# Query groups 1 to 3 of the first half of the tokens as three fp32r products over hi and lo parts, with another bank plan and order of work

## The diff under test

Groups 1 to 3 of the first half go the way of the second half: three fp32r products. ScalarE copies the first half's tokens as hi part (`tokens_hi`), VectorE makes the lo part (`first_lo`); both lie in the hi place of `V1` until the fourth query group is done, and `weight_hi` waits for that. Group 0 stays fp32. Each query weight's hi part is made as the lists allow after its load. The banks of queries, values and maxima change, and so do the lists of all four engines; PV of the first half goes ahead of the second half's scores. The FFN's lists, cut here, change their order only: calls of `hidden`, `down2_hi`, `down2_lo`, `turn_back`, `down1` and `spread_rstd` trade places by a few positions, with the matching ones on the other engines.

```diff
--- before.py
+++ after.py
@@ -93,6 +93,7 @@
         y = xn
         u2s = wqs[:].rearrange("p s g (f r) -> p s (g f) r", r=RANK)
         hs = (qh, ql)
+        x0s = v1s[:, 0, :].rearrange("p (s c t) -> p s c t", s=2, c=DC)
         x1b = xn
         x1t = xt
         sums = wk[:, 0, :].rearrange("p (a t) -> p a t", a=2)
@@ -108,10 +109,10 @@
         quad = stack.enter_context(nc.psum_tensor("quad", [P, J, 512], F32))
         high = [stack.enter_context(nc.psum_tensor(f"bank{i}", [P, 512], F32))[:] for i in range(J, 8)]
         bank = [quad[:, i, :] for i in range(J)] + high
-        ctx_bank, key_bank, val_bank, mean_bank = bank[5], bank[4], bank[6], bank[5]
+        ctx_bank, key_bank, val_bank, mean_bank = bank[5], bank[4], bank[7], bank[5]
         turn_bank = [bank[0:2], bank[4:6]]
-        q_bank = [[bank[6], bank[7], bank[6], bank[7]], [bank[7], bank[6], bank[7], bank[6]]]
-        max_bank = [bank[0:4], [bank[4], bank[5], bank[4], bank[5]]]
+        q_bank = [[bank[7], bank[6], bank[7], bank[6]], [bank[6], bank[7], bank[6], bank[7]]]
+        max_bank = [2 * bank[0:4], 3 * bank[4:6] + 2 * [bank[5]]]
         turned_max = [bank[0], bank[7]]
         y_bank = [[bank[4], bank[5]], [bank[5], bank[0]]]
         sum_bank = [bank[6], bank[6]]
@@ -135,7 +136,7 @@
...
-        xth_done = sem("xth_done"); xtl_done = sem("xtl_done"); wq_hi = sem("wq_hi"); wq_lo = sem("wq_lo")
+        x0_hi = sem("x0_hi"); x0_lo = sem("x0_lo"); xth_done = sem("xth_done"); xtl_done = sem("xtl_done"); wq_hi = sem("wq_hi"); wq_lo = sem("wq_lo")
...
@@ -192,7 +193,7 @@
             def warm_up(n):
                 pe.wait_ge(ident_done, 1)
                 for _ in range(n):
-                    pe.matmul(bank[7][:, 0:P], ident[:], ident[:], start=True, stop=True)
+                    pe.matmul(bank[2][:, 0:P], ident[:], ident[:], start=True, stop=True)
...
@@ -240,31 +241,35 @@
             def project_q(half, g):
                 o = q_bank[half][g]
                 n = G * half + g
-                if half == 0:
+                if n == 0:
                     pe.wait_ge(wq_in[g], DMA)
                 if half == 1 and g == 1:
                     pe.wait_ge(v_done, 1)
                 if n >= 2:
                     pe.wait_ge(q_lo, G if n == G else n - 1)
-                if half == 0:
+                if n == 0:
                     for i, c in enumerate((0, 2, 1, 3)):
-                        if g == 0:
-                            pe.wait_ge(xt_dve if c >= 2 else xt_act, i // 2 + 1)
+                        pe.wait_ge(xt_dve if c >= 2 else xt_act, i // 2 + 1)
                         mm = pe.matmul(o[:, 0:TH], wq[:, g, P * c:P * (c + 1)], xt[:, c, 0:TH],
                                        start=(i == 0), stop=(i == DC - 1))
                 else:
+                    hi, lo = (xth, xtl) if half else (x0s[:, 0], x0s[:, 1])
                     pe.wait_ge(wq_hi, g + 1)
+                    if n == 1:
+                        pe.wait_ge(x0_hi, 2)
                     for c in range(DC):
-                        if g == 0:
+                        if n == G:
                             pe.wait_ge(xth_done, c + 1)
-                        pe.matmul(o[:, 0:TH], wqs[:, 0, g, P * c:P * (c + 1)], xth[:, c, :], start=(c == 0), stop=False)
+                        pe.matmul(o[:, 0:TH], wqs[:, 0, g, P * c:P * (c + 1)], hi[:, c, :], start=(c == 0), stop=False)
+                    if n == 1:
+                        pe.wait_ge(x0_lo, 1)
+                    if n == G:
+                        pe.wait_ge(xtl_done, 1)
+                    for c in range(DC):
+                        pe.matmul(o[:, 0:TH], wqs[:, 0, g, P * c:P * (c + 1)], lo[:, c, :], start=False, stop=False)
                     pe.wait_ge(wq_lo, g + 1)
                     for c in range(DC):
-                        pe.matmul(o[:, 0:TH], wqs[:, 1, g, P * c:P * (c + 1)], xth[:, c, :], start=False, stop=False)
-                    if g == 0:
-                        pe.wait_ge(xtl_done, 1)
-                    for c in range(DC):
-                        mm = pe.matmul(o[:, 0:TH], wqs[:, 0, g, P * c:P * (c + 1)], xtl[:, c, :], start=False,
+                        mm = pe.matmul(o[:, 0:TH], wqs[:, 1, g, P * c:P * (c + 1)], hi[:, c, :], start=False,
                                        stop=(c == DC - 1))
                 mm.then_inc(q_full, 1)
 
@@ -276,10 +281,10 @@
                     pe.wait_ge(kbd_act, 2)
                 if half == 1 and s == 0:
                     pe.wait_ge(u1_done, 1)
-                deep = 4 if half == 0 else 2
+                deep = 4 if half == 0 else 2 if s < 6 else 1
                 if s >= deep:
                     pe.wait_ge(max_done, 2 * G * half + s + 1 - deep)
-                pe.matmul(max_bank[half][s % 4][:, 0:J * N], qh[:, g, tile_cols(t)], kbd[:, g, :],
+                pe.matmul(max_bank[half][s][:, 0:J * N], qh[:, g, tile_cols(t)], kbd[:, g, :],
                           start=True, stop=True).then_inc(max_full, 1)
...
             def turn_max(half):
@@ -322,8 +327,10 @@
                 if half == 0 and g == 0:
                     pe.wait_ge(v_done, 1)
                     pe.wait_ge(ones_done, G)
+                    pe.wait_ge(max_done, 2 * G + 5)
+                    pe.wait_ge(q_lo, 2 * G - 1)
+                if half == 0 and g == 2:
                     pe.wait_ge(max_done, 4 * G)
-                    pe.wait_ge(q_lo, 2 * G)
                 if half == 1 and g == 0:
...
@@ -439,56 +446,56 @@
             warm_up(1)
             warm_up(1)
             warm_up(1)
+            keys(0)
+            turn(0)
+            turn(1)
+            keys(1)
+            keys(2)
+            warm_up(1)
+            project_q(0, 0)
             warm_up(1)
             warm_up(1)
-            keys(0)
+            max_pass(0, 0, 0)
+            project_q(0, 1)
+            max_pass(0, 0, 1)
+            project_q(0, 2)
             warm_up(1)
-            keys(1)
-            turn(0)
-            turn(1)
-            keys(2)
-            project_q(0, 0)
-            warm_up(1)
-            project_q(0, 1)
-            max_pass(0, 0, 0)
-            project_q(0, 2)
-            max_pass(0, 0, 1)
-            turn(2)
             max_pass(0, 1, 0)
             max_pass(0, 1, 1)
             max_pass(0, 2, 0)
+            max_pass(0, 2, 1)
+            turn(2)
             turn(3)
+            project_q(0, 3)
             values(0)
-            project_q(0, 3)
-            max_pass(0, 2, 1)
+            max_pass(0, 3, 0)
             values(1)
+            max_pass(0, 3, 1)
+            mean_u1()
             values(2)
-            max_pass(0, 3, 0)
-            mean_u1()
-            max_pass(0, 3, 1)
             project_q(1, 0)
             project_q(1, 1)
             max_pass(1, 0, 0)
             turn_max(0)
             max_pass(1, 0, 1)
             project_q(1, 2)
+            scores(0, 0)
             max_pass(1, 1, 0)
-            scores(0, 0)
             max_pass(1, 1, 1)
+            project_q(1, 3)
             max_pass(1, 2, 0)
-            project_q(1, 3)
             max_pass(1, 2, 1)
+            scores(0, 1)
             max_pass(1, 3, 0)
+            weights_values(0, 0)
             max_pass(1, 3, 1)
-            scores(0, 1)
+            weights_values(0, 1)
+            weights_values(0, 2)
             turn_max(1)
-            weights_values(0, 0)
-            weights_values(0, 1)
+            weights_values(0, 3)
             scores(1, 0)
-            weights_values(0, 2)
-            weights_values(0, 3)
+            turn_y(0)
             scores(1, 1)
-            turn_y(0)
             weights_values(1, 0)
             weights_values(1, 1)
...
@@ -583,6 +590,10 @@
                     act.activation(xt[:, c, half_cols(0)], turn_bank[0][0][:, TH * c:TH * (c + 1)], ACT.Identity,
                                    bias=col["nb"][:, c:c + 1], scale=col["ng"][:, c:c + 1]).then_inc(xt_act, 1)
 
+            def tokens_hi(i):
+                act.wait_ge(xt_dve if i else xt_act, 2)
+                act.activation(x0s[:, 0, 2 * i:2 * i + 2, :], xt[:, 2 * i:2 * i + 2, 0:TH], ACT.Copy).then_inc(x0_hi, 1)
...
@@ -623,6 +634,7 @@
             def weight_hi(part):
                 cols = slice(D * part, D * (part + 1))
                 act.wait_ge(v1_in, DMA)
+                act.wait_ge(q_full, G)
                 act.activation(v1s[:, 0, cols], v1[:, cols], ACT.Copy).then_inc(v1_hi, 1)
...
@@ -655,64 +667,66 @@
             context()
             query_weight_hi(0)
             turned()
+            tokens_hi(0)
+            tokens_hi(1)
             key_block(2)
+            query_weight_hi(1)
+            key_block(3)
             query(0, 0)
-            key_block(3)
-            query_weight_hi(1)
             query_weight_hi(2)
-            query_weight_hi(3)
             query(0, 1)
             query(0, 2)
+            query_weight_hi(3)
             turned_hi(0)
             turned_hi(1)
+            query(0, 3)
```

(147 more changed lines are left out.)

## The program it belongs to

```python
xn  = layer_norm(norm(x), norm_g, norm_b);  cn = layer_norm(ctx, tnorm_g, tnorm_b)
q   = xn @ Wq + bq;  k = cn @ Wk + bk;  v = cn @ Wv + bv        # per head of 32
x   = x + softmax(q @ k.T / sqrt(32)) @ v
P   = norm(x) @ U1;  H = gelu(P @ V1 + b1)
out = x + (H @ U2) @ V2 + b2
```

## Where the time went without the edit

| what | value |
|---|---|
| three runs | 88.10, 90.71, 91.41 us; median 90.71 |
| profiled execution, its own time | 88.62 us |
| its span, slowest core (others 85.2 to 86.1) | 87.1 us |
| PE busy | 78.2 us, 90% of the span, 707 instructions |
| DVE busy | 56.8 us, 65%, 128 instructions |
| ACT busy | 48.4 us, 56%, 94 instructions |
| POOL busy | 30.6 us, 35%, 41 instructions |
| chain that ended last | PE 72%, DMA 10%, issue 5%, ACT 4% |
| granted TensorE clock | 0.998 to 1.000 on all cores |

### Profiler output for the unedited kernel

One profiled execution on the slowest core, in us unless ns is written; L12 is line 12 of the kernel. 1 busy time (PEld: TensorE's weight loads), 2 busy tenths in 40 slices (PEclk: granted clock), 3 DMA queues, 4 the chain that ended last, 5 costly groups with the idle time before them and its releaser, 6 DMA issues.

```text
span 87.1 us, 2217 instructions; the slowest of 8 cores (85.2 to 87.1 us)
## 1 busy us (share of the span) xinstructions
PE 78.2 (90%) x707; PEld 66.9 (77%) x707; DVE 56.8 (65%) x128; ACT 48.4 (56%) x94; POOL 30.6 (35%) x41
## 2 busy tenths in 40 slices
PE   1998856999999999699899999999999999999950
PEld 1997745888749998466485667999999999999820
DVE  0376546879999976820139534987635865999980
ACT  4204007682820469779986628499898667373000
POOL 3026305059910079502990996000890000000000
PEclk9999999999999999999999999999999999999999
DMA  0979699899872000000000000000000000000056
GB/s 6 215 182 315 194 310 387 249 276 369 285 281 88 0 8 4 0 0 8 0 0 0 11 0 0 0 0 4 8 0 0 0 0 0 4 8 0 24 217 240
DMA packets 3355, 8.04 MB, mean 92 GB/s; under 512 B 502, under 2 KB 579, under 8 KB 3088
## 3 DMA queue, kind: packets, MB, share of 16 engines
q1 hardware_dynamic: 3344, 7.90, 29.9%
HBM read 6.85 MB, written 1.05 MB: 91 GB/s over the span
## 4 chain that ended last, share of the span: by engine, by line
PE 72%; DMA 10%; issue 5%; ACT 4%; SPq 3%; DVE 1%; ACTq 0%; DVEq 0%
DMA wq<-in_Wq 10%; PE bank L253 8%; PE bank L413 4%; PE quad L413 4%; PE bank L394 3%; PE bank L398 3%; PE bank L395 3%; PE bank L229 3%; PE bank L260 3%; PE quad L422 2%; ACT w L605 2%; PE bank L422 2%; PE bank L371 2%; PE bank L263 2%; PE bank L267 2%
## 5 line engine op out<-in xcount | busy, mean ns | idle before, releaser
L899 DVE TENSOR_TENSOR ql<-wv,qh 128x512 fp32r<-128x512 f32 x16 | 11.2, 700 | 3.4 <-ACT qh L652 2.7
L645 ACT ACTIVATE wv<-bank,vec 128x256 f32<-128x256 f32 x22 | 9.2, 472 | 4.2 <-DVE ql L899 3.0
L605 ACT ACTIVATE w<-quad 77x1024 f32<-77x1024 f32 x8 | 7.7, 1016 | 1.6 <-PE quad L317 1.5
L253 PE MATMUL bank<-xt,wq 128*128 128x256 f32 x32 | 7.6, 382 | 0.7 <-ACT xt L583 0.7
L195 PE MATMUL bank<-ident 128*128 128x128 f32 x36 | 6.3, 339 | 1.9 <-POOL ident L1053 1.9
L600 ACT ACTIVATE qh<-bank,vec 128x256 fp32r<-128x256 f32 x8 | 3.8, 472 | 6.9 <-PE bank L267 5.3
L195 PEld LDWEIGHTS bank<-ident 128*128 128x128 f32 x36 | 5.9, 250 | 2.0 <-issue 1.9
L1105 POOL TENSOR_TENSOR wqs<-u,wqs 128x512 fp32r<-128x512 f32 x4 | 5.1, 1276 | 6.6 <-ACT wqs L636 6.6
L253 PEld LDWEIGHTS bank<-xt,wq 128*128 128x128 f32 x32 | 5.9, 190 | 2.0 <-issue 1.3
L1091 POOL TENSOR_TENSOR wqs<-wq,wqs 128x512 fp32r<-128x512 f32 x4 | 5.3, 1322 | 3.7 <-ACT wqs L596 3.7
L394 PE MATMUL bank<-mid,v1s 128*128 128x256 f32 x22 | 6.4, 293 | 0.1
(11 more groups left out here) (162 smaller groups left out, 215.1 us busy)
## 6 DMA issues: line engine op xcount, KB each, us to landing
xs<-in_x SPq DMA_DIRECT2D x4, 256.0 KB, 6.7
wq<-in_Wq SPq DMA_DIRECT2D x4, 256.0 KB, 9.0
v<-in_V SPq DMA_DIRECT2D x1, 1024.0 KB, 15.3
u<-in_U SPq DMA_DIRECT2D x1, 1024.0 KB, 17.2
out<-xs SPq DMA_DIRECT2D x4, 256.0 KB, 2.1
wk<-in_Wk SPq DMA_DIRECT2D x3, 256.0 KB, 5.1
wv<-in_Wv SPq DMA_DIRECT2D x1, 768.0 KB, 11.0
u<-in_U SPq DMA_DIRECT2D x1, 256.0 KB, 12.9
```

Source lines behind the costliest of these rows:

```text
L253: mm = pe.matmul(o[:, 0:TH], wq[:, g, P * c:P * (c + 1)], xt[:, c, 0:TH], start=(i == 0), stop=(i == DC - 1))
L605: act.activation(w[:, half, J * g:J * (g + 1), :], quad[0:N, :, TH * (g % 2):TH * (g % 2 + 1)], ACT.Exp).then_inc(exp_done, 1)
L645: act.activation(h[:, n % 2, TH * i:TH * (i + 1)], h_bank[n % RING][:, TH * i:TH * (i + 1)], ACT.Gelu_apprx_tanh, bias=col["b1"][:, f:f + ...
L899: dve.tensor_tensor(hs[1][:, n % HOLD, :], h[:, n % 2, :], hs[0][:, n % HOLD, :], ALU.subtract).then_inc(h_lo, 1)
```

## Forecast, written ahead of the run

TensorE was taken to bound the kernel where the change acts, beside ScalarE, with VectorE full from 20 to 25 us. The terms -0.9 + 1.0 + 1.2 - 1.3 gave 0.0 us, no change: 89.3 us, range 87.2 to 91.4.

## On the chip

The kernel now needs 3.5% more time.

| what | before | after |
|---|---|---|
| median of all runs | 89.41 us (87.42 to 91.41, 4 runs) | 91.20 us (90.67 to 91.69, 4 runs) |
| ratio to the kernel before | | 1.035, 95% interval 1.028 to 1.042 |
| profiled execution, its own time | 88.62 us | 90.86 us |
| span of the slowest core; median of the cores | 87.1; 85.6 us | 89.3; 88.2 us |
| PE busy | 78.2 us, x707 | 78.5 us, x719 |

What follows compares the result with a forecast made beforehand.

Steps and rivals of the forecast that it cites:

- Price of a group: First half's query groups on TensorE: fp32 1.73 us, fp32r 1.42 us; three groups save 0.9 us.
- two warm-up products fewer: TensorE's warm-ups: two less, said to save nothing that the chain holds.
- The stall at the first max pass: Near 16.5 us TensorE idles some 1.0 us, as ScalarE's two hi parts (1.1 us) precede the first query copy.
- VectorE's load: A 1.22 us subtraction in VectorE's full stretch; second half's group 0 ends about 1.4 us later; +1.2 us in the sum.
- the saving: 0.9 us less TensorE work from three first-half query groups in fp32r, entered in the sum as -0.9.
- What comes back: Second scores ahead of the last two max passes return about 1.3 us; exponents then start near their old time.
- The rival of the prediction: Early stalls not absorbed, later exponents hold TensorE up too: 91.5 us; slower by over 2% had chance 0.15.

Runs made afterwards that it cites:

- the middle as before: Changed kernel with the stretch from the second half's third query group to the first turn of y ordered as in the kernel before; ratio 1.049 (1.034 to 1.064).

## Looking back

### Why the prediction was wrong

**Price of a group: right.** The forecast took 1.73 us for an fp32 query group and 1.42 for an fp32r group, 0.9 us for three. The groups took 1.43 us each in the changed kernel. But it also counted two warm-up products fewer; they are as many as before (36 records), and two of them had moved into the stretch behind the first group, at 0.22 us each.

**The stall at the first max pass: near in size, wrong in its cause.** The forecast was 1.0 us, because ScalarE makes the two hi parts of the tokens ahead of the first query copy. Measured were 1.28 us on half of the cores and up to 1.65 us on the others, the slowest among them. With the groups in fp32 and the hi parts not made the stall was 1.28 us all the same. ScalarE waits for the keys there anyway, and on half of the cores the hi parts (1.15 us) only fill that wait; what holds the query copy up is the weight part (0.63 us) and the key block (0.46 us) that the new list puts ahead of it. On the cores with 1.65 us ScalarE had no wait left, and the hi parts can be the 0.4 us more. That the size came out near is in the main luck.

**VectorE's load: right as a place, and the saving was not there to be subtracted.** The forecast was a query group 0 of the second half that ends 1.4 us late with the saving already counted. Counted from the first query group on the same core, the group behind it starts at 15.55 instead of 13.70 us, so 1.9 us late, and the first scores are 1.64 us late. Up to them VectorE is busy 0.86 us more and idle 0.78 us more than before.

The part by load was shown in the kernel before, where VectorE was busy 16.3 of 17.5 us and its query rests free TensorE's banks: with the parts of the tokens made and not used, and the few calls that go with them, VectorE was busy 1.28 us more, the first scores came 1.11 us late and the last product 0.97 us late. With the weights' parts made early as well, the last product came 1.66 us late with the parts unused and 1.73 us late with the groups in fp32r. So there the saving of 0.9 us on TensorE had no worth: it and the 1.1 us of waits for the parts were both gone by the third max pass. The prediction named VectorE as full, and still took the saving off the sum.

The part by waiting comes with the changed orders, which the forecast charged with nothing. With fp32 groups and no splits they make the first scores 2.43 us late, and 0.99 us with the second query group put ahead of the first max pass again; VectorE was not busier than before in either. The costs do not add: the orders alone cost 2.43 us, the splits alone 1.11, both together 1.64. In the changed orders TensorE's work and stalls count, and taking fp32r and the splits out made the first scores 0.79 us later, not sooner.

**"What comes back": the step that failed.** The forecast said that the move of the second scores ahead of two max passes returns 1.3 us, that from there on the kernel runs as before, and that PV of the first half, moved ahead of the second half's scores, delays their exponents but fills the waits; it stands in the sum with nothing. At the second scores the delay had indeed shrunk, from 1.64 to 0.50 us. That is no gain, for the work that they passed by was still to be done: 6.2 us lie between them and the second half's first scores, where 3.6 did, and those come 3.13 us late. Part of this is the passes and their wait, part is PV. With the middle as before, in the changed kernel, the second scores came 1.23 us later and the second half's first scores 1.24 us sooner. With PV early alone, in the kernel before, those scores came 1.67 us late and the last product 0.76 us. ScalarE sets the pace there (busy 6.44 of 6.50 us from 37.6 to 44.1 us before); PV of the first half doesn't feed it, the second half's scores do. In the changed kernel it waits 0.92 and 1.43 us for them, before 0 and 0.41, and TensorE then waits 0.9 us for exponents ahead of the scores and 0.6 us ahead of the turn back, whose banks the exponents hold.

**The main cause.** The first scores are late by 1.64 us, by more work and more waiting on VectorE, and PV early adds 0.76 us. Their sum, 2.4 us, is what the changed kernel loses from its first query group to its last product (2.37 us on the same core). That the two agree so closely is partly luck: in the kernel before, a delay of the first scores of 1.1 to 1.9 us lost some 0.14 us on its way to the end, and in the changed kernel with the second group first the same 1.64 us gave 2.13 us at the end, not 2.37. The half of 1.64 us that comes with the orders is not pinned to one call: not to the place of the first max pass, for with the second group ahead of it again the first scores came at the same time, within 0.01 us, and VectorE waited elsewhere. Taking PV's new place off the changed kernel was tried and did not show its share, since the lists behind no longer fitted (with the old middle alone it took 4.9% more than the kernel before, with PV alone put back its clock fell). By the ratio the slowest core is 3.1 us up, and the median core of the two profiles 2.6; over all executions on record the median core is 88.2 us against 85.4 to 86.4, on average 2.2 us up. What the slowest core loses beyond that is in the late cores and is open.

**The rival of the prediction** (early stalls not absorbed, exponents late as well, 91.5 us) is what happened, at 91.2 us. That this lies inside the range of the forecast, 87.2 to 91.4 us, is no merit: the range was as wide as the spread of the kernel before (88.1 to 91.41 us), and the change itself, 3.5%, was forecast as none.

### What to carry to other kernels

Before a saving on one engine is put into the sum, ask which engine frees its buffers in that stage: in the kernel before TensorE was busy without a gap up to the first scores, and yet VectorE, full from 20 to 25 us, set the pace; with its orders kept, 0.9 us less of products gave nothing, while 1.3 us more work on VectorE cost 1.1. Price a change of orders by itself, and don't add the prices: orders and splits cost 2.4 and 1.1 us apart and 1.6 together. A delay that shrinks at one landmark because work was moved behind it has not shrunk; take the landmark after the moved work. Where ScalarE's exponents set the pace, the products that feed them go first, and those that only use their results go into the gaps.

### What the runs showed of the hardware

**The clock halved behind two short waits.** With PV put back behind the max passes, TensorE (core 1) waited 0.7 and 0.9 us within 2.1 us, was busy 2.0 of 3.8 us, and then ran 10.6 us at a granted clock of 0.52, mostly its lower level of 1.2 GHz; the same products of weights and values took 0.85 us a step where they had taken 0.43. The changed kernel waits as long in one piece (1.65 us) in another stretch and kept 1.00. By the Trainium skill, "TensorE: Matmul & The Clock Gate", Part 1: The HAM clock gate, the throttled state is the default and activity releases it. The trace agrees that the fall followed a stretch of low activity; no run varied the waits alone.

**VectorE operations take longer beside GpSimd's.** An addition of 128x512 on VectorE, both inputs in SBUF, took 0.68 us alone and 1.25 us where a GpSimd addition had started 0.6 us earlier; GpSimd's next one took 1.72 us, not 1.27. By the Trainium skill, "SBUF — State Buffer", section Who interferes with whom, a VectorE instruction with two SBUF inputs contends with a GpSimd instruction that reads SBUF, and the order of issue decides which one blocks. The trace agrees: the slow addition ended 0.55 us after the GpSimd one that it met, nearly the 0.68 us that it takes alone. Operations with one input grew too: a cast of 128x256 took 1.14 us instead of 0.29 where a GpSimd subtraction had started 0.3 us earlier. So the order of a list decides not only when an operation runs but how long it takes.
